# The second attention of a three-layer hybrid: probabilities used unturned, scores made twice

## The diff under test

The norm moves into the phase, in two halves, and the projections of the second batch are put between heads of the first. Queries and keys are split once more into high and low, written to DRAM, and fetched as stacks of 48 rows a head, so that one product with 48 contraction rows gives what three gave (query parts high, low, high against key parts high, high, low). Scores are made twice. The first set, queries by keys, gives only the row maxima. Their negatives are split in two on GpSimd, turned on TensorE, copied out by ScalarE, and placed by two DMA transfers as two further rows of the query stack; the key stack has ones there. The second set is made with keys by queries and has the maximum already subtracted, so ScalarE takes the exponential alone. The result lies as the value product wants it: it is moved as FP32 past a stationary tile of 16 value columns and 16 columns of ones, which gives the row's sum too. Four heads share an output bank; their outputs are turned, divided by the sum, turned again and projected. The loop over batches is written out.

```diff
+MHA_ROWS, MHA_SHIFTED = 3 * MHA_D, 3 * MHA_D + 2
+MHA_LEAD = 3
...
+class MhaNorm:
...
+    def turn(self, pe, b):
+        for t in range(QT):
+            pe.wait_ge(self.normed.sem, self.normed.at(QT * b + t + 1))
+            for kt in range(KT):
+                ins = pe.transpose(self.banks[b][kt][:, t * P:(t + 1) * P],
+                                   self.xn[:, QT * b + t, kt * P:(kt + 1) * P], self.c.ident[:, :])
+        ins.then_inc(self.turned.sem, 1)
...
+        qs, ks = [sb(n, [P, MHA_HEADS // 2, TOK], F32R) for n in ("qs", "ks")]
+        v = sb("v", [P, TILES, MHA_HEADS, V_COLS])
+        prob = [sb(f"prob{n}", [P, PROB_COLS]) for n in range(2)]
...
+        ROWS_OF = ((d_hi, d_lo, d_hi), (d_hi, d_hi, d_lo))
...
+        def store_rows(sp, b, half, which):
+            n = 2 * half + which
+            for i, src in sorted(enumerate(ROWS_OF[which]), key=lambda block: block[1] is d_lo):
+                done = lo_done if src is d_lo else hi_done
+                sp.wait_ge(done.sem, done.at(4 * b + n + 1))
+                sp.dma_start(scratch[b, half, which, :, i, :, :],
+                             src[:, n, b * SEQ:(b + 1) * SEQ].bitcast(F32)).then_inc(stored[2 * b + half].sem, 16)
+
+        def fetch_stack(sp, b, half, pairs, which, into):
+            sp.wait_ge(stored[2 * b + half].sem, stored[2 * b + half].at(96))
+            for odd in range(2):
+                sp.dma_start((qs, ks)[which][64 * odd:64 * odd + MHA_ROWS, 4 * half + pairs.start:4 * half + pairs.stop,
+                                             b * SEQ:(b + 1) * SEQ].bitcast(F32),
+                             scratch[b, half, which, :, :, :, :].rearrange("(p o) i r s -> o (i r) p s", o=2)[
+                                 odd, :, pairs, :]).then_inc(into.sem, 16)
+
...
+        def scores(pe, u, i):
+            b, h, base, pair = unit(u)
+            t, e = i, QT * u + i
+            if i == 0:
+                pe.wait_ge(stack_of(u).sem, stack_of(u).at(64))
+            pe.wait_ge(maxed.sem, maxed.at(e - 1))
+            w = max(256, P * (t + 1))
+            pe.matmul(S[e % 2][:, 0:w], qs[base:base + MHA_ROWS, pair, b * SEQ + t * P:b * SEQ + (t + 1) * P],
+                      ks[base:base + MHA_ROWS, pair, b * SEQ:b * SEQ + w], start=True, stop=False, skip_group_check=True)
+            pe.matmul(S[e % 2][:, t * P:(t + 1) * P], eye16[:, :], mask16[:, :], start=False, stop=True,
+                      skip_group_check=True).then_inc(scored.sem, 1)
+
+        def maximum(dve, u, i):
+            t, e = i, QT * u + i
+            dve.wait_ge(scored.sem, scored.at(e + 1))
+            dve.tensor_reduce(negmax[:, u, t:t + 1], S[e % 2][:, 0:P * (t + 1)], AX_X, ALU.max, negate=True
+                              ).then_inc(maxed.sem, 1)
...
+        def split_shift(pool, u):
+            pool.wait_ge(maxed.sem, maxed.at(QT * (u + 1)))
+            pool.tensor_copy(shift[:, u, 0:QT], negmax[:, u, :]).then_inc(shift_hi.sem, 1)
+            pool.wait_ge(shift_hi.sem, shift_hi.at(u + 1))
+            pool.tensor_tensor(shift[:, u, QT:2 * QT], negmax[:, u, :], shift[:, u, 0:QT].bitcast(F32), ALU.subtract
+                               ).then_inc(shift_lo.sem, 1)
...
+        def turn_shift(pe, u):
+            pe.wait_ge(shift_lo.sem, shift_lo.at(u + 1))
+            pe.wait_ge(rows_done.sem, rows_done.at(u))
+            pe.transpose(turned_rows, shift[:, u, :].bitcast(F32), c.ident[:, :]).then_inc(shift_turned.sem, 1)
...
+        def take_rows(act, u):
+            act.wait_ge(shift_turned.sem, shift_turned.at(u + 1))
+            act.copy(rows[:, u % 4, :], turned_rows).then_inc(rows_done.sem, 1)
+
+        def place_rows(sp, u):
+            b, h, base, pair = unit(u)
+            sp.wait_ge(rows_done.sem, rows_done.at(u + 1))
+            for n in range(2):
+                row = qs[base + MHA_ROWS + n:base + MHA_ROWS + n + 1, pair, b * SEQ:(b + 1) * SEQ].bitcast(F32)
+                sp.dma_start(bass.AP(tensor=row.tensor, offset=row.offset, ap=[list(row.ap[0]), [P, QT], [1, P]]),
+                             rows[n * QT:(n + 1) * QT, u % 4, :]).then_inc(rows_in[u % 4].sem, 16)
+
+        def rescore(pe, u, kt):
+            b, h, base, pair = unit(u)
+            if kt == 0:
+                pe.wait_ge(ones_in.sem, ones_in.at(32))
+                pe.wait_ge(rows_in[u % 4].sem, rows_in[u % 4].at(32 * (u // 4 + 1)))
+            pe.wait_ge(exped.sem, exped.at(QT * u + kt - 1))
+            q0 = min(kt * P, SEQ - 256)
+            pe.matmul(T[kt % 2][:, 0:SEQ - q0], ks[base:base + MHA_SHIFTED, pair, b * SEQ + kt * P:b * SEQ + (kt + 1) * P],
+                      qs[base:base + MHA_SHIFTED, pair, b * SEQ + q0:(b + 1) * SEQ], start=True, stop=False,
+                      skip_group_check=True)
+            pe.matmul(T[kt % 2][:, kt * P - q0:(kt + 1) * P - q0], mask16[:, :], eye16[:, :], start=False, stop=True,
+                      skip_group_check=True).then_inc(rescored.sem, 1)
...
+        def exp(act, u, kt):
+            act.wait_ge(rescored.sem, rescored.at(QT * u + kt + 1))
+            act.wait_ge(pv_done.sem, pv_done.at(u - 1))
+            q0 = min(kt * P, SEQ - 256)
+            act.activation(prob_part(u, kt, kt, QT), T[kt % 2][:, kt * P - q0:SEQ - q0], ACT.Exp
+                           ).then_inc(exped.sem, 1)
...
+        def values(pe, u, kt):
+            b, h = divmod(u, MHA_HEADS)
+            g, j = divmod(u, MHA_GROUP)
+            if kt == 0:
+                pe.wait_ge(exped.sem, exped.at(QT * (u + 1)))
+                pe.wait_ge(v_done.sem, v_done.at(2 * (b + 1)))
+                if j == 0:
+                    pe.wait_ge(o_taken.sem, o_taken.at(g - 1))
+            ins = pe.matmul(O[g % 2][j * V_COLS:(j + 1) * V_COLS, kt * P:SEQ], v[:, QT * b + kt, h, :],
+                            prob_part(u, kt, kt, QT), start=kt == 0, stop=kt == QT - 1, skip_group_check=True)
+            if kt == QT - 1:
+                ins.then_inc(pv_done.sem, 1)
...
+                norm.turn(pe, 0)
+                job_pe(pe, ("qk", 0, 0))
+                job_pe(pe, ("qk", 0, 1))
+                norm.turn(pe, 1)
+                job_pe(pe, ("qk", 0, 2))
+                job_pe(pe, ("qk", 0, 3))
+                job_pe(pe, ("v", 0, 0))
+                job_pe(pe, ("v", 0, 1))
+                pe.wait_ge(tables.sem, tables.at(32))
+                pe.wait_ge(norm.lo_done.sem, norm.lo_done.at(KT * BATCH))
+                for u in range(MHA_LEAD):
+                    for i in range(QT):
+                        scores(pe, u, i)
+
...
-                with pe.Fori(0, BATCH) as b:
-                    for n in range(JOBS):
-                        qk_pe(pe, b, n)
...
+                for u in range(MHA_LEAD - 1):
+                    turn_shift(pe, u)
+                for u in range(MHA_UNITS):
                     for t in range(QT):
-                        scores(pe, b, 0, t)
-                    for h in range(MHA_HEADS):
-                        for t in range(QT):
-                            if h + 1 < MHA_HEADS:
-                                scores(pe, b, h + 1, t)
-                            a.turn(pe, MHA_HEADS * b + h, h % 2, t)
-                            if h > 0 and t in (1, 3):
-                                values(pe, b, h - 1, [0] if t == 1 else [1, 2, 3])
-                        if h == MHA_HALF + 1:
-                            out_project(pe, b, 0)
-                    values(pe, b, MHA_HEADS - 1, [0, 1, 2, 3])
-                    out_project(pe, b, 1)
+                        if u + MHA_LEAD < MHA_UNITS:
+                            scores(pe, u + MHA_LEAD, t)
+                        rescore(pe, u, t)
+                        if u >= 1:
+                            values(pe, u - 1, t)
+                        if t == 1 and u + MHA_LEAD - 1 < MHA_UNITS:
+                            turn_shift(pe, u + MHA_LEAD - 1)
+                        if t == 2 and u in MHA_X_AT:
+                            job_pe(pe, MHA_X_AT[u])
+                for t in range(QT):
+                    values(pe, MHA_UNITS - 1, t)
+                job_pe(pe, ("t", 1, 3))
+                job_pe(pe, ("z", 1, 1))
+                job_pe(pe, ("o", 1, 0))
+                job_pe(pe, ("o", 1, 1))
...
-        norm_phase(c, "bn", c.x, False)
-        mha_phase(c, "b")
+        mha_phase(c, "b", scratch)
         ffn(c, "f1", w_table)
```

More of the change, by code:

```diff
@@ new lines, with __init__, part, moments @@
+MHA_X = [("qk", 0, 0), ("v", 0, 0), *MHA_X_AT.values(), ("t", 1, 3), ("z", 1, 1), ("o", 1, 0)]
+class MhaNorm:
+    def __init__(self, c, ctx, name, banks, xn):
+        sb = lambda n, s: c.sb(ctx, f"{name}_{n}", s)
+        sem = lambda n: c.sem(ctx, f"{name}_{n}")
+        self.c, self.banks, self.xn = c, banks, xn
+        self.stats, self.mv = sb("stats", [P, TILES, 6]), sb("mv", [P, TILES, 2])
+        self.sd, self.rstd = sb("sd", [P, TILES]), sb("rstd", [P, TILES])
```

(289 more changed lines are left out.)

84 lines of the change are left out of this document (32 added, 52 removed).

## The program it belongs to

```python
def _L0_attn_b_ref(x, Wq, Wk, Wv, Wo):       # x + _L0_attn_b_ref(_layernorm(x), ...)
    ...
    att = jnp.einsum('bhtd,bhsd->bhts', q, k) / jnp.sqrt(jnp.asarray(hd, x.dtype))
    att = att + mask                          # causal
    w = jax.nn.softmax(att, axis=-1)
    z = jnp.einsum('bhts,bhsd->bhtd', w, v)
    return z.transpose(0, 2, 1, 3).reshape(B, T, D) @ Wo.T
```

## Baseline

| | us |
|---|---|
| median of 3 runs (2636.19 to 2638.1) | 2636.68 |
| the profiled execution, and its span | 2636.34, 2634.6 |
| TensorE busy over the span | 2442.0 (93%) |
| VectorE, ScalarE, GpSimd busy | 1856.9, 1529.2, 1345.9 |
| the block's norm begins | 1417.6 |
| first scores of batch 0, last scores of batch 1 | 1462.2, 1716.7 |
| last addition to the residual begins, two tiles of 1.28 us | 1727.9 |

### Profiler output for the unedited kernel

One profiled execution on the slowest core, in us unless ns is written; L12 is line 12 of the kernel. 1 busy time (PEld: TensorE's weight loads), 2 busy tenths in 40 slices (PEclk: granted clock), 3 DMA queues, 4 the chain that ended last, 5 costly groups with the idle time before them and its releaser, 6 DMA issues. The chain is left out here.

```text
span 2634.6 us, 48739 instructions
## 1 busy us (share of the span) xinstructions
PE 2442.0 (93%) x14504; PEld 2055.1 (78%) x14504; DVE 1856.9 (70%) x3953; ACT 1529.2 (58%) x3729; POOL 1345.9 (51%) x1362
## 2 busy tenths in 40 slices
PE   5899999779999999789996999978999999969998
PEld 2788888668888888678885676757888888858887
DVE  5788888778888888645555465677888888755555
ACT  2566666467877787433332454557878777623333
POOL 1566666367767676223333333448767676413232
PEclk8899999889999999889998798989999999979999
DMA  1000000100101000033331000010000000023332
GB/s 35 12 11 10 13 9 10 40 13 21 33 1 33 1 24 1 14 102 104 111 107 51 1 1 1 0 42 19 25 17 19 16 21 3 1 67 110 109 108 86
DMA packets 100587, 92.46 MB, mean 35 GB/s; under 512 B 12050, under 2 KB 90178, under 8 KB 100420
## 3 DMA queue, kind: packets, MB, share of 16 engines
q1 hardware_dynamic: 100420, 90.45, 11.1%
HBM read 89.09 MB, written 1.32 MB: 34 GB/s over the span
## 5 line engine op out<-in xcount | busy, mean ns | idle before, releaser
L286 POOL TENSOR_TENSOR f0g_prob<-f0g_prob,f0g_rinv 128x128 f32<-128x128 f32 (+3 forms) x256 | 230.5, 901 | 134.6 <-DVE f0g_rinv L279 128.8
L286 POOL TENSOR_TENSOR f1g_prob<-f1g_prob,f1g_rinv 128x128 f32<-128x128 f32 (+3 forms) x256 | 230.7, 901 | 134.2 <-DVE f1g_rinv L279 128.6
L1737 POOL TENSOR_TENSOR f1e_scaled<-f1e_gate,f1e_weight 128x512 f32<-128x512 f32 x66 | 85.4, 1294 | 239.8 <-ACT f1e_gate L1724 236.8
L1737 POOL TENSOR_TENSOR f0e_scaled<-f0e_gate,f0e_weight 128x512 f32<-128x512 f32 x66 | 85.4, 1294 | 239.7 <-ACT f0e_gate L1724 236.7
L286 POOL TENSOR_TENSOR a_prob<-a_prob,a_rinv 128x512 f32<-128x512 f32 x128 | 133.3, 1041 | 132.8 <-DVE a_rinv L279 129.9
L307 ACT CAST f0g_pt_hi<-f0g_T 128x128 fp32r<-128x128 f32 (+3 forms) x256 | 109.4, 428 | 90.1 <-PE f0g_T L293 89.8
L286 POOL TENSOR_TENSOR b_prob<-b_prob,b_rinv 128x128 f32<-128x128 f32 (+3 forms) x128 | 91.9, 721 | 135.9 <-DVE b_rinv L279 135.8
L307 ACT CAST f1g_pt_hi<-f1g_T 128x128 fp32r<-128x128 f32 (+3 forms) x256 | 109.4, 428 | 89.3 <-PE f1g_T L293 88.9
L263 DVE TENSOR_REDUCE f0g_negmax<-f0g_S 128x1 f32<-128x128 f32 (+3 forms) x256 | 124.0, 484 | 44.9 <-PE f0g_S L258 44.7
L263 DVE TENSOR_REDUCE f1g_negmax<-f1g_S 128x1 f32<-128x128 f32 (+3 forms) x256 | 124.0, 484 | 44.7 <-PE f1g_S L258 44.6
L273 ACT ACTIVATE f1g_prob<-f1g_S,f1g_negmax 128x128 f32<-128x128 f32 (+3 forms) x256 | 136.1, 532 | 25.6 <-DVE f1g_negmax L263 22.4
(11 more groups left out here) (522 smaller groups left out, 9709.4 us busy)
## 6 DMA issues: line engine op xcount, KB each, us to landing
f0e_weight<-w_table SPq DMA_DIRECT2D x33, 512.0 KB, 3.7
f1e_weight<-w_table SPq DMA_DIRECT2D x33, 512.0 KB, 3.6
hT<-in_L_ffn_Wo SPq DMA_DIRECT2D x64, 128.0 KB, 2.1
f0g_wq_raw<-in_L_ffn_Wq SPq DMA_DIRECT2D x32, 128.0 KB, 2.3
f0m_raw<-in_L_ffn_Wg SPq DMA_DIRECT2D x32, 128.0 KB, 2.1
f0m_raw<-in_L_ffn_Wu SPq DMA_DIRECT2D x32, 128.0 KB, 2.3
f0m_raw<-in_L_ffn_Wd SPq DMA_DIRECT2D x32, 128.0 KB, 2.2
f1g_wq_raw<-in_L_ffn_Wq SPq DMA_DIRECT2D x32, 128.0 KB, 2.3
```

What stands on the lines that cost most here:

```text
L286: pool.tensor_tensor(part, part, self.rinv[:, n].broadcast_to([P, w]), ALU.mult).then_inc(self.normed.sem, 1)
L1737: pool.tensor_tensor(scaled[half][:, :], gate[half][:, :], weight[slot][:, half * 512:half * 512 + 512], ALU.mult).then_inc(weighed.sem, 1)
```

## Timing with the edit

Change in run time: +0.49%.

The changed kernel takes 2653.18 us (median of 13 executions), the kernel before 2636.07 us: a ratio of 1.0049, 95% interval 1.0029 to 1.007. It is slower by half a per cent, where 2572 us was forecast. The ratio leaves out the four longest executions (2676.64 to 2696.42 us), in which the granted clock was lowest; the other nine lie between 2629.62 us, at a mean granted clock of 0.951, and 2657.88 us, at 0.939.

A forecast was written before the change was run, and what follows sets the result against it. TensorE was taken to bound the stage: start 36, heads 182, projections and turns 18, tail 10 us, 246 against 311, so 65 less, with 5 said to be added back; forecast 2572 us, range 2535 to 2605.

The forecast's parts named there:

- 20 changes at 0.08 us: In each head on TensorE: about 20 changes of operand shape at 0.08 us, within 2.1 us that also holds eight masks.
- 5.7 us a head: New head on TensorE: score sets 1.3 us, FP32 product 2.3, masks and shape changes 2.1; 5.7 against 7.1.
- 1.6 was put: In each new head: the shape changes, about 20 at 0.08 us.
- 4.1 was put: Rest of a new head: two score sets 1.3 us, FP32 product 2.3, eight masks at 0.06.
- 7.1 us as the old head: Old head between 1530 and 1585 us: 293 matmul records at 38 a head, 7.7 heads, 7.1 us each.
- The sum: The new stage: start 36 us, 32 heads 182, projections and turns 18, tail 10; 246 against 311.
- the case of a slower kernel: Clock near one half and row transfers holding each head: about 10 us a head, stage 384, kernel 2710; chance 0.04.
- 246 us: The whole new stage, forecast at 246 us against 311 before, 65 less.
- the start: Opening of the stage: 36 us, as stores, fetches and row transfers through DRAM eat most of the merged norm's saving.
- The other terms: Rest of the stage: second batch's projections and turns between heads 18 us, the tail 10.
- The 5 us that the prediction added back: On top of the stage's 246 us: 5 us for transfers that arrive late.
- the whole 65: Saving forecast for the stage: 246 us against 311, 65 less, before 5 added back.

## Looking back

### Why the prediction was wrong

**The main cause is the price of changing TensorE's operand shape.** The change replaced trains of like products (three of 32 rows, ten transposes, twelve of 128 rows) by single ones of alternating shape: 48 rows, a mask of 128 rows, 50 rows, a mask, 32 stationary columns. A head that streams fewer columns takes 6.97 us at the full clock, the old head 6.40. With every product given one shape, at the same count and the same streamed columns (which leaves the attention itself out), it took 4.57 us and the kernel 2534.8 us. With the products of the change in another order, so that two of five changes in a step go, it took 5.30 us and the kernel 2564.9 us, against 2653.2; some of that is due to two score products that then ran side by side. In the profiled executions of both the half clock in the middle of the stage was gone as well, which cost the changed kernel 35 us. So the work that the change brings in was no mistake; the order in which it is issued turned a gain into a loss.

**The step that failed: 20 changes at 0.08 us, 5.7 us a head.** The prediction did count the changes of shape; it sized them wrongly. The 0.08 was the extra time between a 512-column score pass and its mask, 0.32 us against 0.24. That extra stays when mask and scores have one shape (0.32 and 0.31 us in the two runs that did so), so it is not what a change of shape costs. The price stood elsewhere in the kernel before:

```profile
1518.54 0.39 PE L293 MATMUL b_T<-ident_sb,b_prob 128*128 128x128 f32 x2
1518.68 0.48 PE L53 MATMUL b_O<-b_pt_hi,b_v_hi 128*128 128x512 f32 x1
1519.00 0.39 PE L54 MATMUL b_O<-b_pt_hi,b_v_lo 128*128 128x512 f32 x1
1519.23 0.39 PE L55 MATMUL b_O<-b_pt_lo,b_v_hi 128*128 128x512 f32 x1
1519.55 0.43 PE L53 MATMUL b_S<-b_qk_hi 32*128 32x384 f32 x1
```

Between two 512-column products of one shape and type are 0.23 us (1519.00 to 1519.23); from the last of them to one of 32 rows, of the same type, 0.32. The 0.32 us behind the first product of the train are no price of shape, since the transposes ahead of it have its shape. The old kernel paid for a change once for a train; the new one pays it at each product. By the runs a change costs 0.12 us on the average, 2.40 us a head, where 1.6 was put; the rest of a head takes 4.57 where 4.1 was put, and the 0.08 ahead of each of eight masks, which belongs there, would be 0.64 by estimate. The Trainium skill says in "TensorEngine Tiling (Array Packing)", section Key Properties, that changing the tiling mode, not just the tile, drains TensorE. The trace agrees that a change takes time: 0.16 to 0.17 us from a mask to a product of another shape, 0.04 to 0.07 to one of its own. Whether that time is a drain, no run here shows.

**The second: 7.1 us as the old head.** That was an average of 55 us at a granted clock of 0.91. In heads at the full clock it took 6.40 us, so even 5.7 would have left a gain of 0.7 us a head there, not 1.4. The sum set heads at the full clock against an old stage of 311 us that held stretches at half clock, so it counted on the new heads to keep the clock up.

**The third: nothing was put down for the clock.** It stood only in the case of a slower kernel, with a chance of 0.04 and together with row transfers that hold every head; the clock came, the transfers did not hold the heads. In the profiled execution the granted clock fell to half at about 1569 us, after heads at the full clock with short products and little side work, and stayed there for seven heads. They took 87.1 us; at the spacings of like heads at the full clock (three of 6.97, three of 7.55, one of 8.87) 52.4, so 35 us were lost. Of the difference to the kernel before the clock makes up less, since that one's heads ran at a mean clock of 0.86, the changed kernel's at 0.81. Reordered, the kernel holds the full clock through its heads after the first two, and its executions lie within 4.2 us, against 28 us of the nine of the change that the ratio uses. With dense bursts added in ten heads the fall in the middle does not come, but the opening heads stay at half clock 30 us longer, and the kernel takes 2640.6 us with some 16 us of added work. What exactly makes the clock fall is not shown by these runs, only that the fall in the middle came among such heads and was gone when their order or shapes changed or bursts were added; like heads later in the same execution kept the full clock. The Trainium skill explains falls, in "TensorE: Matmul & The Clock Gate", section HAM oscillation, by gaps in which TensorE idles; here it fell after a stretch (1475 to 1565 us) with TensorE read as busy 90.00 of 90.00 us, so the busy rows do not warn of it.

**The sum.** 246 us were forecast for the stage, 328 measured. Some 29 heads at 1.27 us more are 37, of which 0.8 us a head, 23 in all, is the price of the changes; the clock in the middle 35; the start 41.5 (to 1456.15) for 36, and head 1 mostly at half clock (13.07 us for 8.55) the remaining 10. The other terms cancel to within a us. The 5 us that the prediction added back for late transfers are not in its 2572, which is 2637 less the whole 65.

**What held.** TensorE bounds the stage, ScalarE and VectorE are well below it (28.02 and 26.23 of 90 us), and the trips through DRAM cost TensorE time at the start alone: 7.7 us of waits for stacks and 3.2 ahead of the first second scores. No wait for a transfer shows in the heads behind.

### What to carry to other kernels

Count TensorE's changes of operand shape, not only its columns: at 0.12 us each they cost 2.40 us a head, more than the 1.3 us (an estimate at 0.24 us for 512 columns) that two score products in three had taken. Putting products of one shape next to each other took the kernel from 1.0049 of the old time to 0.9746 without removing one, the half clock and the products that ran side by side included. Price a change by two products that differ in shape alone, such as 0.32 us to a product of another shape against 0.23 to one of the same, and take a stage's pace from stretches at the full clock. When executions of one kernel spread by 1%, look at the granted clock before looking for a wait: here 2629.62 us came with 0.951 and 2657.88 us with 0.939.

### What was not expected of the hardware

Two score products on different halves of the rows, next to each other in the order, started within 0.01 us and ran side by side: in the reordered kernel both at 1528.43 us, with the next mask at 1528.86, the 0.43 us that the longer one takes alone in the changed kernel. This is what the Trainium skill describes in "TensorE: Matmul & The Clock Gate", section Part 3, for tiles in distinct row groups. With dense bursts added, a burst of six 512-column products in head 0 and a projection of the same size in head 1 passed without a rise of the clock, which came only at about 1503 us; in the profiled changed kernel it rose at about 1474 us, during that projection.
